# Graph attention on one core: edge weights formed in one VectorE pass over a sign mask, with one exponential factor folded into h

## What was changed

`E` is dropped. The mask is turned into +1 or -1 by Sign, and its transposed bytes enter as a number: `W = max(r, g) * T`, one VectorE instruction of 512 columns for each half of a pair, negative where the mask is not set. ScalarE rounds with Relu, and `w_lo = max(W, 0) - w_hi` is one VectorE instruction over all 1024 columns; GpSimd has no part in it. The factor `q = exp(h2 + ...)` is folded into the rows of `h`: GpSimd forms `hq = h*q` in four instructions of 256 columns for each chunk, ScalarE writes `h_hi` with the scale `q` in four instructions where it was one, and columns 256 and 257 of `h_hi` hold `q` and its rest for the denominator. The column sum of `h` is four float32 matmuls for each chunk where it was eight float32r ones. The scores of a chunk are formed one chunk ahead where it was earlier, `x` of odd chunks has its own buffer, and the four evacuations of a block stand together.

```diff
+        xo = sb("xo", [P, G, D], f32)
+        hq = sb("hq", [P, G, D], f32)
...
-        q_all = sb("q_all", [P, NT], f32)
-        f_all = sb("f_all", [P, NT], f32)
+        g_all = sb("g_all", [P, NT], f32)
+        q4 = sb("q4", [P, CI, G], f32)
...
+                pool.wait_ge(s_z, c + 1)
+                pool.wait_ge(s_ex, c + 1)
+                if not isinstance(c, int) or c > 0:
+                    pool.wait_ge(s_hl, c)
+                pool.sem_inc(s_pgate, 1)
+                for e in range(G):
+                    last = nc.gpsimd.tensor_scalar(hq[:, e, :], h[:, e, :], q4[:, parity, e:e + 1], 1.0,
+                                                   ALU.mult, ALU.mult)
+                last.then_inc(s_hq, 1)
                 pool.wait_ge(s_hh, c + 1)
+                pool.wait_ge(s_hq, c + 1)
                 tiles = ds(G * c, G)
-                nc.gpsimd.tensor_tensor(h_lo[:, tiles, 0:D], h[:, :, :], h_hi[:, tiles, 0:D].bitcast(f32),
-                                        ALU.subtract).then_inc(s_hl, 1)
+                nc.gpsimd.tensor_tensor(h_lo[:, tiles, 0:D], hq[:, :, :], h_hi[:, tiles, 0:D].bitcast(f32),
+                                        ALU.subtract)
+                nc.gpsimd.tensor_tensor(h_hi[:, tiles, D + 1:WC],
+                                        q4[:, parity, :].rearrange("p (e o) -> p e o", o=1),
+                                        h_hi[:, tiles, D:D + 1].bitcast(f32), ALU.subtract).then_inc(s_hl, 1)
...
-            def subtract(g, k, early, ps):
-
-                pool.wait_ge(s_hi, g + 1)
-                if not early:
-                    pool.wait_ge(s_used, g + 1 - LL)
-                nc.gpsimd.tensor_tensor(w_lo[:, k % LL, PAIR - ps:PAIR], W[:, k % 2, PAIR - ps:PAIR],
-                                        w_hi[:, k % HL, PAIR - ps:PAIR].bitcast(f32), ALU.subtract).then_inc(s_lop, 1)
...
-                nc.scalar.activation(r_all[:, k], h12[:, parity, 0, :], ACT.Exp, bias=nshift[:, 0:1], scale=1.0 - SLOPE)
-                nc.scalar.activation(f_all[:, k], h12[:, parity, 1, :], ACT.Exp, bias=nsum[:], scale=SLOPE)
-                nc.scalar.activation(q_all[:, k], h12[:, parity, 1, :], ACT.Exp, bias=nshift[:, 1:2]).then_inc(s_ex, 1)
+                if not isinstance(c, int) or c > 1:
+                    act.wait_ge(s_hl, c - 1)
+                nc.scalar.activation(r_all[:, k], h12[:, parity, 0, :], ACT.Exp, bias=nn[:], scale=1.0 - SLOPE)
+                nc.scalar.activation(g_all[:, k], h12[:, parity, 1, :], ACT.Exp, bias=nn[:], scale=SLOPE - 1.0)
+                nc.scalar.activation(q4[:, parity, :], h12[:, parity, 1, :], ACT.Exp, bias=nn[:]).then_inc(s_ex, 1)
...
-                nc.scalar.activation(h_hi[:, ds(G * c, G), 0:D], h[:, :, :], ACT.Copy).then_inc(s_hh, 1)
+                act.wait_ge(s_ex, c + 1)
+                for e in range(G):
+                    nc.scalar.activation(h_hi[:, ds(G * c + e, 1), 0:D], h[:, e:e + 1, :], ACT.Copy,
+                                         scale=q4[:, parity, e:e + 1])
+                nc.scalar.activation(h_hi[:, ds(G * c, G), D:D + 1],
+                                     q4[:, parity, :].rearrange("p (e o) -> p e o", o=1), ACT.Copy).then_inc(s_hh, 1)
...
-                                     ACT.Copy, bias=-0.5, scale=1.0, saturate=False).then_inc(s_mask, 1)
+                                     ACT.Sign, bias=mhalf[:, 0:1], scale=1.0, saturate=False).then_inc(s_mask, 1)
...
-                nc.scalar.activation(w_hi[:, k % HL, :], W[:, k % 2, :], ACT.Copy).then_inc(s_hi, 1)
+                nc.scalar.activation(w_hi[:, k % HL, :], W[:, k % 2, :], ACT.Relu).then_inc(s_hi, 1)
...
-                    if first and not first_block and kc == 1:
-                        evacuate(b - 1, range(2, G))
...
+                        if first and not first_block and k == 1:
+                            evacuate(b - 1, range(0, G))
...
-                        if first_block and not last and k % 2 == 0:
-                            h_rows(it * CI + kc + 2, kc)
-                            round_h(it * CI + kc + 2, kc)
-                        if first and not first_block and k == 1:
-                            evacuate(b - 1, range(0, 2))
...
-            def factors(b, c, g, k):
-
-                if not isinstance(g, int) or g > 1:
-                    dve.wait_ge(s_w, g - 1)
+            def weights(b, c, c_tot, g, k, early):
+
+                dve.wait_ge(s_T, c_tot + 1)
+                if not early:
+                    dve.wait_ge(s_lo, g - 1)
                 for u in range(2):
                     e = 2 * (k % 2) + u
-                    last = nc.vector.tensor_scalar(E[:, k % 2, u * BLK:(u + 1) * BLK], r_rep[:, b % 2, :],
-                                                   q_all[:, ds(G * c + e, 1)], f_all[:, ds(G * c + e, 1)],
-                                                   ALU.mult, ALU.max)
-                last.then_inc(s_e, 1)
-
-            def weights(c_tot, g, k, wait):
-
-                dve.wait_ge(s_T, c_tot + 1)
-                dve.wait_ge(s_e, g + 1)
-                if wait:
-                    dve.wait_ge(s_lo, g - 1)
-                    dve.wait_ge(s_lop, g - 1)
-                kc = k // 2
-                e0 = 2 * (k % 2)
-                nc.vector.scalar_tensor_tensor(W[:, k % 2, :].rearrange("p (e i) -> p e i", e=2),
-                                               T8[:, kc, e0:e0 + 2, :], 0.0,
-                                               E[:, k % 2, :].rearrange("p (e i) -> p e i", e=2),
-                                               ALU.is_gt, ALU.mult).then_inc(s_w, 1)
-
-            def subtract(g, k, early, ps):
+                    last = nc.vector.scalar_tensor_tensor(W[:, k % 2, u * BLK:(u + 1) * BLK], r_rep[:, b % 2, :],
+                                                          g_all[:, ds(G * c + e, 1)], T8[:, k // 2, e, :],
+                                                          ALU.max, ALU.mult)
+                last.then_inc(s_w, 1)
+
+            def subtract(g, k, early):
 
                 dve.wait_ge(s_hi, g + 1)
                 if not early:
                     dve.wait_ge(s_used, g + 1 - LL)
-                nc.vector.tensor_tensor(w_lo[:, k % LL, 0:PAIR - ps], W[:, k % 2, 0:PAIR - ps],
-                                        w_hi[:, k % HL, 0:PAIR - ps].bitcast(f32), ALU.subtract).then_inc(s_lo, 1)
+                nc.vector.scalar_tensor_tensor(w_lo[:, k % LL, :], W[:, k % 2, :], 0.0, w_hi[:, k % HL, :].bitcast(f32),
+                                               ALU.max, ALU.subtract).then_inc(s_lo, 1)
...
-            scores(1, 1)
-            stats(1, 0)
             dve.wait_ge(s_rr, 1)
-            factors(0, 0, 0, 0)
-            weights(0, 0, 0, False)
 
...
-                    if not (first_block and first and k < 2):
-                        subtract(g - 2, (k + 2) % 4, first_block and first, PS0 if first_block else PS)
-                    if first_block and (k == 1 or k == 3 and not last):
-                        dve.wait_ge(s_ex, c + 2)
-                    if k < PI - 1:
-                        factors(b, it * CI + (k + 1) // 2, g + 1, k + 1)
-                    elif not last:
-                        factors(b, it * CI + CI, g + 1, 0)
-                    elif not last_block:
-                        dve.wait_ge(s_rr, b + 2)
-                        factors(b + 1, 0, g + 1, 0)
-                    if first_block and k % 2 == 0 and not (first and k == 0):
-                        if not (last and k == 2):
-                            scores(c + 1, (kc + 1) % 2)
-                        if not last:
-                            stats(it + 1, kc)
+                    early = first_block and first and k < 2
+                    if first_block and not last and k % 2 == 0:
+                        stats(it + 1, kc)
+                    if not early:
+                        subtract(g - 2, (k + 2) % 4, first_block and first)
+                    if first_block and k % 2 == 0:
+                        dve.wait_ge(s_ex, c + 1)
+                    weights(b, c, n * CI + kc, g, k, early)
+                    if first_block and k % 2 == 0 and not (last and k == 2):
+                        scores(c + 1, (kc + 1) % CI)
                     if first and not first_block and k == 3:
                         denominators(b - 1)
-                    if not (first_block and first and k == 0):
-                        weights(n * CI + kc, g, k, not (first_block and first and k < 2))
...
                 for e in range(G):
-                    for part, h in enumerate((h_hi, h_lo)):
-                        last = nc.tensor.matmul(hs_ps[:, 0:D], ones[:],
-                                                h[:, ds(G * c + e, 1), 0:D].rearrange("p o d -> p (o d)"),
-                                                start=start and e == 0 and part == 0,
-                                                stop=stop and e == G - 1 and part == 1, skip_group_check=True)
```

(148 more changed lines are left out.)

5 lines of the change are left out of this document (removed).

## What the kernel has to compute

```python
h = jnp.maximum(_layernorm(x, axis=-1), 0.0)
h1 = h @ a[:d]
h2 = h @ a[d:]
e = jax.nn.leaky_relu(h1 + h2.T, negative_slope=0.01)
attention = jnp.where(adj > 0, e, NEG_BIG)
attention = jax.nn.softmax(attention, axis=1)
out = x + attention @ h
```

## The kernel as it stood

| what | value |
|---|---|
| median of three runs | 1762.6 us |
| span of the profiled execution | 1762.0 us |
| VectorE (DVE) busy | 1739.6 us, 99% |
| TensorE (PE) busy | 1650.0 us, 94%, 13504 matmuls |
| ScalarE (ACT) busy | 1131.3 us, 64% |
| GpSimd (POOL) busy | 684.8 us, 39% |
| chain that ended last | DVE 65%, issue 17%, PE 15% |
| chain by line | `w_lo` L504 24%, `W` L494 20%, `E` L480 19% |
| GpSimd's part of `w_lo`, 320 columns, L274 | 482 times, 913 ns of one |

### Profiler output for the unedited kernel

How to read it: one execution, slowest core, us unless ns; L and a number is a source line. 1 busy time by engine, 2 the same in 40 slices (tenths; PEclk the granted TensorE clock), 3 DMA queues, 4 the chain that set the end, 5 groups by cost and what they waited for, 6 DMA issues and landing times.

```text
span 1762.0 us, 42910 instructions
## 1 busy us (share of the span) xinstructions
PE 1650.0 (94%) x13504; PEld 1636.3 (93%) x13504; DVE 1739.6 (99%) x2501; ACT 1131.3 (64%) x1094; POOL 684.8 (39%) x744
## 2 busy tenths in 40 slices
PE   3666699999999999999999999999999999999998
PEld 3666699999999999999999999999999999999998
DVE  8999999999999999999999999999999999999998
ACT  5555566666666676666667666666666666666664
POOL 4555542424334242433324243432424243342423
PEclk9788799999999999999999999999999999999999
DMA  5323245454555555554555454554545555455452
GB/s 185 120 95 132 95 144 178 170 180 163 187 176 174 176 178 171 177 177 165 190 168 189 167 190 167 174 183 167 190 167 182 175 168 188 168 182 175 169 182 91
DMA packets 145744, 294.08 MB, mean 167 GB/s; under 512 B 4928, under 2 KB 9536, under 8 KB 145728
## 3 DMA queue, kind: packets, MB, share of 16 engines
q1 hardware_dynamic: 141408, 278.15, 46.5%
q10 hardware_dynamic: 4320, 15.73, 2.4%
HBM read 285.47 MB, written 8.39 MB: 167 GB/s over the span
## 4 chain that ended last, share of the span: by engine, by line
DVE 65%; issue 17%; PE 15%; DVEq 2%; ACT 1%; DMA 0%; ACTq 0%; POOL 0%; SPq 0%
DVE w_lo L504 24%; DVE W L494 20%; DVE E L480 19%; PE acc L639 5%; PE acc L642 4%; PE acc L641 4%; DVE rep L470 1%; PE T L595 1%; DVEq L491 1%; DVE bst L452 1%; ACT hb L323 1%; ACT stage L323 0%; DVEq L165 0%; PE hs_ps L620 0%; DVE hs_ps L470 0%
## 5 line engine op out<-in xcount | busy, mean ns | idle before, releaser
L639 PE MATMUL acc<-h_hi,w_hi 128*128 (+1 forms) x4096 | 1198.3, 293 | 79.6 <-DVE w_lo L504 33.7
L642 PE MATMUL acc<-h_hi,w_lo 128*128 (+1 forms) x4096 | 1168.2, 285 | 0.0
L641 PE MATMUL acc<-h_lo,w_hi 128*128 (+1 forms) x4096 | 1163.1, 284 | 0.0
L274 POOL TENSOR_TENSOR w_lo<-W,w_hi 128x320 fp32r<-128x320 f32 (+1 forms) x512 | 498.1, 973 | 976.1 <-PE acc L642 911.0
L639 PEld LDWEIGHTS acc<-h_hi,w_hi 128*128 128x128 f32 x4096 | 787.1, 192 | 88.7 <-issue 65.8
L359 ACT ACTIVATE w_hi<-W 128x1024 fp32r<-128x1024 f32 x512 | 542.9, 1061 | 503.0 <-DVE W L494 497.2
L641 PEld LDWEIGHTS acc<-h_lo,w_hi 128*128 128x128 f32 x4096 | 792.1, 193 | 0.0
L642 PEld LDWEIGHTS acc<-h_hi,w_lo 128*128 128x128 f32 x4096 | 787.5, 192 | 0.0
L494 DVE SCALAR_TENSOR_TENSOR W<-T,E 128x1024 f32<-128x1024 int8 x512 | 620.1, 1211 | 0.8 <-DVE w_lo L504 0.2
L480 DVE TENSOR_SCALAR E<-r_rep,q_all,f_all 128x512 f32 (+1 forms) x1024 | 562.5, 588 | 1.0 <-ACT r_rep L366 1.0
L504 DVE TENSOR_TENSOR w_lo<-W,w_hi 128x704 fp32r<-128x704 f32 (+1 forms) x512 | 537.8, 1050 | 3.0 <-PE acc L642 2.4
(11 more groups left out here) (60 smaller groups left out, 293.3 us busy)
## 6 DMA issues: line engine op xcount, KB each, us to landing
adj_in<-in_adj_dram SPq DMA_DIRECT2D x256, 1024.0 KB, 5.2
xb<-in_x_dram ACTq DMA_DIRECT2D x15, 512.0 KB, 3.3
out_dram<-xb ACTq DMA_DIRECT2D x15, 512.0 KB, 2.8
xb<-in_x_dram SPq DMA_DIRECT2D x8, 512.0 KB, 3.3
stage<-in_x_dram SPq DMA_DIRECT2D x8, 512.0 KB, 3.9
adj_in<-in_x_dram SPq DMA_DIRECT2D x1, 512.0 KB, 3.3
out_dram<-adj_in SPq DMA_DIRECT2D x4, 128.0 KB, 1.9
r_rep<-in_L_gnn_a_dram SPq DMA_DIRECT2D x1, 256.0 KB, 4.7
```

Of the source, the lines that this page charges most:

```text
L274: nc.gpsimd.tensor_tensor(w_lo[:, k % LL, PAIR - ps:PAIR], W[:, k % 2, PAIR - ps:PAIR], w_hi[:, k % HL, PAIR - ps:PAIR].bitcast(f32), ALU. ...
L639: nc.tensor.matmul(acc[:, t, 0:WC], w_hi[:, k % HL, cols], rhs_hi, start=start and u == 0, stop=False)
L641: nc.tensor.matmul(acc[:, t, 0:D], w_hi[:, k % HL, cols], rhs_lo, start=False, stop=False)
L642: last = nc.tensor.matmul(acc[:, t, 0:WC], w_lo[:, k % LL, cols], rhs_hi, start=False, stop=stop and u == 1)
```

## A guess before measuring

TensorE was to become the bound at 3.1 us for a pair. Pace 24 us, block edges 4 us, first block even and head 2 us sum to 30 us less: 1732 us, range 1710 to 1755 us.

## Timing with the edit

Run time went down by 4.1%.

The changed kernel takes 1689.2 us (median of four runs, 1688.88 to 1690.27) against 1762.35 us for the kernel before on the same chip: a ratio of 0.9586, with a 95% interval from 0.9573 to 0.96.

What follows compares the result with a forecast made beforehand.

Steps and rivals of the forecast that it cites:

- The direction and the new bound: Whole kernel: faster by over 0.2% with chance 0.88; after the first block TensorE becomes the bound, 3.1 us for a pair.
- VectorE's need for a pair: After the first block: about 2.4 us, with `W` about 1.2 us and `w_lo` the same, 0.7 us under TensorE.
- The first block: First block, each chunk: 1.8 us of `E` removed, `w_lo` about 0.8 us longer twice, four `hq` passes added; taken as even.
- the stretch of 2.61 us: First block, VectorE: a score of 0.46 us stretched to 2.61 us beside GpSimd's pass over `h`.
- The strongest way to a slower kernel: First block: `hq` passes hold VectorE about 4 us in each of 14 chunks; with other prices 84 us, 1816 us; slower 0.08.
- The other two prices in that sum: First block, slower case: float32 column sums and switching between Sign and Exp add 1 us each in each chunk.
- the pace of a pair: After the first block: 480 pairs go from 3.15 to 3.1 us each on TensorE, giving 24 us.
- the edges: At the 15 block edges: four evacuations in one group may save another 4 us.
- The head: Before the first weights: one chunk of scores less, about 4 us, most of it shifted rather than saved, counted as 2 us.

## Looking back

### Why the prediction was wrong

**The direction and the new bound: right.** The prediction said that TensorE becomes the bound at about 3.1 us for a pair, and that VectorE, rid of `E`, would need less. The changed kernel has TensorE busy for 600 of 600 us, 5065 matmuls, 3.1 us for 26, and VectorE 512 of 600 us. VectorE's need for a pair was put at 2.4 us and is 2.63 us, since `W` in two instructions takes 1.41 us and not 1.2; it changed nothing, as TensorE's 3.1 us stay above it.

**The first block: the step that failed.** The prediction took it as even: 1.8 us of `E` saved in a chunk, twice 0.8 us added to `w_lo`, and GpSimd's new `hq` passes a danger. It became 44.3 us shorter, 14.0 us to 10.8 us for a chunk, and this is the main cause of the result, 44 of the 73 us: a term put at nothing was the largest of all. VectorE's own work was judged nearly right, 0.8 us longer for a chunk with its short waits; what went away is contention, 4.3 us held before and 0.3 us after. In the kernel before, GpSimd's `h_lo` pass and its two 768-column `w_lo` passes each held one VectorE instruction till they ended: scores (the row products of `h` with `a`) of 0.46 us took 2.42 and 2.06 us, a `w_lo` of 0.41 us took 1.15 us, 4.3 us lost for a chunk. The prediction read the stretch of 2.61 us and put it down to the pass over `h`, which it took to stay; it didn't ask which passes did the rest, or where they would fall in the new order. With nothing but the 768 columns moved from GpSimd to VectorE, which gives VectorE 1.6 us more work in a chunk, the old kernel became 12 us faster (1750.6 us); with the pass over `h` made a short copy as well, 32 us (1730.6 us). With one more GpSimd pass for each chunk put into the changed kernel, beside the scores, 31 us came back (1720.5 us), 2.2 us for each chunk with a score of 2.42 us among them. With the 768 columns moved and the pass over `h` made a copy, the second block starts 33 us earlier than before, although VectorE has 1.6 us more to do in a chunk and the short copy still holds `E` for 0.8 us. The change removed the holds in two ways: GpSimd's `w_lo` passes are gone, and `h_lo` now starts 0.2 us behind VectorE's `w_lo`, so that it is GpSimd that waits. How the change's remaining parts (`E`, the new `W`, the order) share in the 44 us was not tried one by one; the sum over one chunk gives them, taken together and with the short waits, a loss of 0.8 us.

**The strongest way to a slower kernel, four `hq` passes that hold VectorE like `h_lo`: it didn't happen.** They take 1.84 us in a chunk and fall beside the statistics, which keep their 1.40 us, and beside `W`, which reads PSUM and one tensor of SBUF and keeps its 1.41 us. That is luck of place, not harmlessness: a one-operand pass of 2.78 us added to the changed kernel behind `h_lo` stretched a score by 0.8 us and, by shifting `h_lo` onto the scores, made the kernel 33 us slower (1722.7 us). The other two prices in that sum, 1 us for the float32 column sums and 1 us for switching between Sign and Exp, didn't come either: the column sums keep TensorE busy 33 us in all where it was 34, and ScalarE loads a table once, at the very start.

The Trainium skill states the rule behind this on the page "SBUF — State Buffer", section "Who interferes with whom": VectorE and GpSimd share a port pair as an exclusive lock, whoever starts first keeps it for the whole instruction, and a VectorE instruction with at most one SBUF input outside the two-port modes doesn't contend. The traces agree on who waits and on who is spared: a score (two SBUF inputs) 2.42 us instead of 0.46 when GpSimd's subtraction was first, `h_lo` 3.10 us instead of 2.2 when `w_lo` was first, `W` and the statistics unmoved. They don't agree that the lock always lasts for the whole instruction: beside the added one-operand pass of 2.78 us the score was held for 0.8 us and ended 1.46 us before the pass, and three more scores ran beside it at 0.46 us. There the measurement decides; why that pass lets go early stays open.

**The later blocks: the sum right, the reason not.** The prediction gave 24 us for the pace of a pair, 3.15 us down to 3.1 us (unrounded, its own figures give 20 us), and 4 us for the edges, where one block of 512 rows follows another; about 30 us came, and that the sums agree is luck. But the kernel before wasn't slowed by VectorE in every pair: in the middle of a block its windows hold 87 or 88 matmuls in 10.12 us, the pace of the changed kernel (86 or 87 in 9.91 us). The mean of 3.15 us for a pair hid a loss of about 1.9 us at the two ends of each block, 77 and 82 matmuls in the first and last tenth where the middle has 87 or 88. The grouping of the evacuations in the old kernel alone gave 10 us (1752.3 us), more than the 4 us granted to it, and in the changed kernel undoing it costs nothing (1689.2 us), so there the lead that VectorE has over TensorE seems to do the same work; that is our reading and no run tested it. The rest, the loss in the last tenth of a block, goes together in the trace with GpSimd's output passes; no run tested it alone.

**The head:** 2 us less were forecast. The load of `a` landed 1.4 us later in the profiled run (VectorE's first instruction at 7.24 us instead of 5.88), and whether the 2 us came can't be told apart from the first block's 44 us, which 14 chunks account for without it.

### What to carry to other kernels

Where VectorE is full, take its stretched instructions first: list for each one the GpSimd instruction that was running when it started, and count what goes away if that pass moves, is shortened, or falls beside an instruction that isn't held. Handing columns from VectorE to GpSimd can cost VectorE more than they took: here two passes of 768 columns on GpSimd held it 2.3 us in a chunk, and doing them itself took 1.6 us. And divide a mean pace by place before using it: a stage with a slow edge and a full middle looks like a stage that is a little slow all along, and a repair at the edge may be worth its whole price or nothing, by how much lead the other engine has.

### What the runs showed of the hardware

- A busy VectorE is not a working VectorE: in the first block before it was busy for 89.15 of 90 us, and yet held by GpSimd for 4.3 us of a 14 us chunk.
- The hold is one-sided by order of start: score 2.42 us behind `h_lo`; `h_lo` 3.10 us behind `w_lo` (2.2 us alone).
- A hold can be shorter than the pass that causes it: 0.8 us on a score beside a one-operand pass of 2.78 us, which went on for 1.46 us after that score.
- A copy of 1024 columns on GpSimd took 1.04 us, the multiplication by a constant 2.78 us beside scores, and the subtraction of two tensors 2.2 to 2.4 us.
- ScalarE's Sign over 2048 columns took 1.99 us where Copy took 1.90 us, and the traces of the kernel before and of the changed one both have one table load, 1.28 us, in the changed one serving Relu, Exp, Copy and Sign.
